# The five blocks of four pieces moved ahead of the last three experts' first blocks

**Trace summary.** The page is one execution under the profiler, slowest core; times in us unless marked ns, Lnnn a source line. Parts: engine busy times, 40 slices in busy tenths (PEclk is TensorE's granted clock), DMA queues, the critical chain, the costliest instruction groups (busy, mean ns, idle before and its releaser), DMA issues.

```text
span 250.8 us, 5202 instructions
## 1 busy us (share of the span) xinstructions
PE 225.2 (90%) x1561; PEld 179.2 (71%) x1561; DVE 180.1 (72%) x639; ACT 110.6 (44%) x312; POOL 116.2 (46%) x139
## 2 busy tenths in 40 slices
PE   0689999999999999999999999888789999999930
PEld 0434767787977977868968879775389999997510
DVE  2734388989999999999988889886526656655430
ACT  2035453545436247147246272550056766665410
POOL 1322244344133267266353486847106676757460
PEclk9998699999999999999999999999999999999995
DMA  6999999999800002002011394223585676664210
GB/s 145 308 329 359 350 246 354 348 334 295 277 2 3 1 34 96 0 33 97 0 64 66 110 309 170 91 100 128 169 236 148 184 204 172 205 205 124 68 30 13
DMA packets 30973, 40.16 MB, mean 160 GB/s; under 512 B 3929, under 2 KB 26080, under 8 KB 30936
## 3 DMA queue, kind: packets, MB, share of 16 engines
q1 hardware_dynamic: 27704, 31.31, 43.1%
q0 software_dynamic: 3232, 8.41, 9.3%
HBM read 24.80 MB, written 16.22 MB: 164 GB/s over the span
## 4 chain that ended last, share of the span: by engine, by line
PE 58%; DVE 11%; issue 11%; DMA 6%; POOL 4%; SPq 4%; ACT 3%; ACTq 0%; POOLq 0%; DVEq 0%
PE bank L743 12%; PE bank L832 8%; PE bank L786 7%; PE bank L764 6%; PE bank L852 5%; POOL out L677 4%; DMA out<-tok 3%; PE bank L773 3%; PE bank L750 3%; SPq L547 3%; PE bank L804 2%; PE bank L704 2%; DMA w_gu<-in_L_wmod 1%; PE bank L794 1%; DMA tok<-sorted_rows 1%
## 5 line engine op out<-in xcount | busy, mean ns | idle before, releaser
L677 POOL DMA_INDIRECT out<-tok x37 | 36.5, 988 | 31.1 <-DVE tok L1682 19.7
L614 POOL TENSOR_TENSOR arena<-arena 128x512 f32<-128x512 f32 x16 | 20.3, 1267 | 46.7 <-issue 36.9
L628 POOL DMA_INDIRECT sorted_rows<-tok,pos_all x32 | 32.0, 1002 | 11.3 <-issue 8.1
L743 PE MATMUL bank<-arena,late 128*128 128x512 f32 x64 | 35.5, 664 | 1.2 <-ACT arena L1098 0.9
L1017 PE MATMUL bank<-tok,w_gu 128*128 128x128 f32 x256 | 33.9, 276 | 0.9 <-ACT tok L1304 0.9
L832 PE MATMUL bank<-late 128*128 128x256 f32 x128 | 32.7, 380 | 0.0
L1017 PEld LDWEIGHTS bank<-tok,w_gu 128*128 128x128 f32 x256 | 31.1, 192 | 1.3 <-ACT tok L1304 0.8
L1671 DVE TENSOR_TENSOR tok<-tok,bank 128x256 f32<-128x256 f32 x37 | 15.6, 421 | 22.9 <-PE bank L1049 11.6
L1413 DVE TENSOR_TENSOR arena<-bank,tab 128x512 f32<-128x512 f32 x32 | 21.7, 678 | 7.2 <-PE bank L743 7.1
L786 PEld LDWEIGHTS bank<-arena 128*128 128x128 f32 x160 | 21.3, 191 | 7.2 <-issue 6.5
L764 PE MATMUL bank<-arena 128*128 128x128 f32 (+3 forms) x64 | 23.7, 456 | 0.3 <-ACT arena L1109 0.3
(11 more groups left out here) (166 smaller groups left out, 438.6 us busy)
## 6 DMA issues: line engine op xcount, KB each, us to landing
sorted_rows<-w_gu SPq DMA_DIRECT2D x1, 6352.5 KB, 24.9
tok<-sorted_rows SPq DMA_DIRECT2D x32, 192.5 KB, 3.2
w_gu<-in_L_ffn_routed_gate_w SPq DMA_DIRECT2D x4, 1024.0 KB, 13.2
w_gu<-in_L_ffn_routed_up_w SPq DMA_DIRECT2D x4, 1024.0 KB, 11.8
tok<-in_L_attn_x SPq DMA_DIRECT2D x8, 256.0 KB, 5.3
sorted_rows<-sorted_rows SPq DMA_DIRECT2D x20, 48.1 KB
tok<-sorted_rows SPq DMA_DIRECT2D x20, 48.1 KB
out<-tok POOLq DMA_INDIRECT x37
```

What stands on the lines that cost most here:

```text
L614: nc.gpsimd.tensor_tensor(qkt[:, b.k % 2, m], rope_parts[:, 2 * m], rope_parts[:, 2 * m + 1], ALU.add).then_inc(rot_done, 1)
L628: nc.gpsimd.indirect_dma_start(out=sorted_rows, out_offset=bass.IndirectOffsetOnAxis(ap=pos_all[:, b.k, j:j + 1], axis=0), in_=tok[:, b.k, ...
L677: nc.gpsimd.indirect_dma_start(out=out_rows, out_offset=bass.IndirectOffsetOnAxis(ap=rows_in[:, o.k % RING, C_NUM:C_NUM + 1].bitcast(I32), ...
L743: nc.tensor.matmul(to[:, :], w_qk[:, n], ht[:, b.k % 2], start=True, stop=True).then_inc(full, 1)
```

**Starting point.**

| | us |
|---|---|
| time, median of 3 runs | 251.62 |
| profiled execution, its own time | 252.57 |
| its span | 250.8 |
| TensorE busy in the span | 225.2 (90%) |
| TensorE busy in the 47.3 us from 181.6 to 228.9 (blocks 0 to 31) | 46.41 |
| step of TensorE in blocks 4 to 31, from one turning of rows to the next | 1.45 |
| longest idle time of TensorE in blocks 29 to 36 ahead of the last products | 0.50 |
| last matmul ends | 241.7 |

**Task.**

```python
logits = x @ gate_w
topk_ids = jnp.argmax(logits, axis=-1)
scores = jax.nn.sigmoid(jnp.max(logits, axis=-1))[:, None]
sorted_x = (x * scores)[jnp.argsort(topk_ids)]
tokens_per_expert = jnp.zeros((E,), jnp.int32).at[topk_ids].add(1)
g = _grouped_mm(sorted_x, routed_gate_w, tokens_per_expert)
u = _grouped_mm(sorted_x, routed_up_w, tokens_per_expert)
d = _grouped_mm(jax.nn.silu(g) * u, routed_down_w, tokens_per_expert)
routed_out = d[jnp.argsort(order)]
...
x = x + gb * (shared_out + routed_out)
```

**Modification.** Blocks 29 to 33 become the blocks of pieces, and blocks 34 to 36 the first blocks of experts 29 to 31. A helper tells which kind a block is and which expert a first block belongs to; every engine's waits and buffers follow the new order. SyncE issues the loads of blocks 27 and 28 behind the last tail write, then waits for all the tail writes, then issues the 20 loads of pieces, then the loads of the last three first blocks. The number of loads, matmuls, copies and stores stays the same; ScalarE's weight copies stay in blocks 1 to 30.

```diff
@@ -44,6 +44,9 @@
 PARTS = [0, E + 5, E + 12, BLOCKS]
+
+QUADS = PARTS[1] - E
+FIRST_QUAD = E - 3
 BLOCKS_PER_LOAD = 8
@@ -439,9 +442,19 @@
         def in_range(b, n):
             return 0 <= b.k < n
+        def of_pieces(k):
+
+            return FIRST_QUAD <= k < FIRST_QUAD + QUADS or k >= PARTS[1]
+
         def overflow(b):
-            return b.k - E
+
+            return b.k - FIRST_QUAD if b.k < PARTS[1] else b.k - E
+
+        def expert_of(b):
+
+
+            return b.k if b.k < FIRST_QUAD else b.k - QUADS
         def pieces_in(end):
@@ -450,7 +463,7 @@
         def landed_rows(b):
-            return sum(16 * (1 if k < E else PIECES) for k in range(b.k % RING, b.k + 1, RING))
+            return sum(16 * (PIECES if of_pieces(k) else 1) for k in range(b.k % RING, b.k + 1, RING))
         def row_starts(engine, rows, b, n):
@@ -527,34 +540,38 @@
                     o = b + -RING
                     sp.wait_ge(unsorted[o.k % 4], o.turn(4, 16, 16))
-            def load_first(e):
-
-                room_for(At(e))
-                sp.dma_start(rows_in[:, e % RING], sorted_rows[(E - e) * P:(E - e + 1) * P, :]
-                             ).then_inc(rows_in_s[e % RING], 16)
+            def load_first(b):
+
+                e = expert_of(b)
+                room_for(b)
+                sp.dma_start(rows_in[:, b.k % RING], sorted_rows[(E - e) * P:(E - e + 1) * P, :]
+                             ).then_inc(rows_in_s[b.k % RING], 16)
-            def load_overflow(first, end):
-
-                sp.wait_ge(tails_kept, 16 * pieces_in(end))
-                for k in range(first, end):
-                    room_for(At(k))
-                    for m, row in enumerate(row_starts(mybir.EngineType.SP, first_row, pieces_in(k), PIECES)):
-                        sp.dma_start(rows_in[m * PIECE:(m + 1) * PIECE, k % RING], sorted_rows[bass.ds(row, PIECE), :]
-                                     ).then_inc(rows_in_s[k % RING], 16)
-
-            for e in range(E):
-                load_first(e)
-                if e == TAILS_FROM - 1:
+            def load_pieces(b):
+
+                room_for(b)
+                o = overflow(b)
+                for m, row in enumerate(row_starts(mybir.EngineType.SP, first_row, PIECES * o, PIECES)):
+                    sp.dma_start(rows_in[m * PIECE:(m + 1) * PIECE, b.k % RING], sorted_rows[bass.ds(row, PIECE), :]
+                                 ).then_inc(rows_in_s[b.k % RING], 16)
+
+            for k in range(PARTS[1]):
+                if of_pieces(k):
+                    if k == FIRST_QUAD:
+                        sp.wait_ge(tails_kept, 16 * PIECES * QUADS)
+                    load_pieces(At(k))
+                    continue
+                load_first(At(k))
+                if k == TAILS_FROM - 1:
                     sp.wait_ge(expert_done, EXPERT_STEPS)
-                n = e - (TAILS_FROM - 1)
-                if 0 <= n < pieces_in(PARTS[1]):
+                n = k - (TAILS_FROM - 1)
+                if 0 <= n < PIECES * QUADS:
                     blank_tails(n, n + 1)
-            load_overflow(E, PARTS[1])
@@ -1011,10 +1031,10 @@
                 if b.k >= 3:
                     pe.wait_ge(c_act, b.count(1, -2))
                 to = RU[b.k % 3]
-                if b.k < E:
+                if not of_pieces(b.k):
                     for n in range(2 * FC):
-                        last = nc.tensor.matmul(to[:, n * P:(n + 1) * P], w_gu[:, b.k, n * P:(n + 1) * P], rows_t[:, b.k % 2],
+                        last = nc.tensor.matmul(to[:, n * P:(n + 1) * P], w_gu[:, expert_of(b), n * P:(n + 1) * P], rows_t[:, b.k % 2],
                                                 start=True, stop=True)
                     last.then_inc(c_gfull, 1)
@@ -1034,19 +1054,19 @@
                     pe.wait_ge(c_aout, o)
                 for ch in range(FC):
                     last = nc.tensor.transpose(RA[:, ch * P:(ch + 1) * P],
-                                               r_act[:, b.k % 2, ch * P:(ch + 1) * P], ident)
+                                               r_act[:, o % 2, ch * P:(ch + 1) * P], ident)
                 last.then_inc(c_afull, 1)
             def expert_down(b):
-                if b.k < E:
+                if not of_pieces(b.k):
                     pe.wait_ge(c_act, b.count(1, 1))
                 else:
                     pe.wait_ge(c_aout, overflow(b) + 1)
                 if b.k >= 2:
                     pe.wait_ge(c_mul, b.count(1, -1))
                 for ch in range(FC):
-                    if b.k < E:
-                        last = nc.tensor.matmul(RD[b.k % 2][:, 0:D], r_act_t[:, b.k % 3, ch], w_down[:, b.k, ch],
+                    if not of_pieces(b.k):
+                        last = nc.tensor.matmul(RD[b.k % 2][:, 0:D], r_act_t[:, b.k % 3, ch], w_down[:, expert_of(b), ch],
                                                 start=(ch == 0), stop=(ch == FC - 1))
                         continue
                     for rows, w in pieces_of(b, 2 * F + ch * D, D):
@@ -1058,17 +1078,17 @@
                 if in_part(b + 1):
                     rows_turned(b + 1)
                 if in_part(b):
-                    if b.k < E and b.k % 8 == 0:
-
-                        pe.wait_ge(s_down_w[b.k // 8], 16)
-                    if b.k == E:
+                    if not of_pieces(b.k) and expert_of(b) % 8 == 0:
+
+                        pe.wait_ge(s_down_w[expert_of(b) // 8], 16)
+                    if b.k == FIRST_QUAD:
                         pe.wait_ge(expert_done, EXPERT_STEPS)
-                    if b.k >= E and (b.k - max(E, part_start())) % BLOCKS_PER_LOAD == 0:
+                    if of_pieces(b.k) and (b.k - max(FIRST_QUAD, part_start())) % BLOCKS_PER_LOAD == 0:
                         experts_of(b.k)
@@ -1667,7 +1687,7 @@
                         if overflow(b) >= 2:
                             dve.wait_ge(c_afull, overflow(b) - 1)
-                        dest = r_act[:, b.k % 2]
+                        dest = r_act[:, overflow(b) % 2]
                     V.tensor_tensor(dest, r_silu[:, b.k % 2], RU[b.k % 3][:, F:2 * F], ALU.mult).then_inc(c_act, 1)
                 o = b + -2
```

More of the change, by code:

```diff
@@ L568, in _ @@
                         blank_tails(k, min(k + 4, pieces_in(PARTS[n + 1])))
-                    load_overflow(PARTS[n], PARTS[n + 1])
+                    sp.wait_ge(tails_kept, 16 * pieces_in(PARTS[n + 1]))
+                    for k in range(PARTS[n], PARTS[n + 1]):
+                        load_pieces(At(k))
                     landed(PARTS[n + 1])
@@ L989, in experts_of @@
             def experts_of(k):
-                first, end = pieces_in(k), pieces_in(min(k + BLOCKS_PER_LOAD, part_end()))
+                first = PIECES * overflow(At(k))
+                end = min(first + PIECES * BLOCKS_PER_LOAD, pieces_in(part_end()))
                 _, values = nc.values_load_multi_w_load_instructions(
@@ L1070, in block_step @@
                     expert_down(b + -2)
-                if in_part(b + -1) and (b + -1).k >= E:
+                if in_part(b + -1) and of_pieces((b + -1).k):
                     act_turned(b + -1)
@@ L1269, in copies @@
             def copies(b):
-                if b.k < E:
+                if b.k < PARTS[1]:
                     piece, rest = divmod(b.k - SPARES_FROM, 2)
@@ L1286, in copies_for @@
             def copies_for(o):
-                if SPARES <= o < overflow(At(part[1])):
+                if SPARES <= o < part[1] - E:
                     experts_of_pieces(o)
@@ L1297, in block_step @@
                     for n in range(SPARES_AHEAD):
-                        copies_for(overflow(b) + 1 + n)
+                        copies_for(overflow(b + 1) + n)
                 n = b + 1
@@ L1311, in block_step @@
                 o = b + -1
-                if in_part(o) and o.k >= E:
+                if in_part(o) and of_pieces(o.k):
                     act.wait_ge(c_afull, overflow(o) + 1)
```

**Predicted.** TensorE sets the pace with SyncE's issuing close behind; late piece loads stall it. 4.6 us later less 1.1 at the end, net about +3.4, taken as +3.3 for a possibly sooner start: 254.9 us, range 252.9 to 256.4.

**Effect.** Change in run time: +2.0%.

The changed kernel takes 256.4 us (median of 8 runs) against 251.9 us; the ratio to the kernel before is 1.0199, 95% interval 1.016 to 1.0238, so it is 2% slower, about 5.0 us. Its first trace is of the one slow execution among the eight (260.14 us, left out of the ratio), which lost 1.8 us before the stage of the blocks began.

What follows compares the result with a forecast made beforehand.

Steps and rivals of the forecast that it cites:

- TensorE would stall at the first blocks of pieces: At block 29: four pieces come at 224.5 us or after, while TensorE turns its rows at 222.89, so it stalls.
- The forecast of the last up-projection: Block stage: blocks 31 to 36 follow the awaited landing, about 9.2 us against 4.1; less 0.5 earlier start, 4.6 us later.
- The anchor of that sum: Block 32's pieces, the fourth block of pieces, land at about 232.5 us, against 233.02 before; later blocks are counted from there.
- how much sooner the loads start: SyncE's 20 piece loads start at about 219.3 us, not 219.78, held by the last tail write's landing; 0.5 us gained.
- the step that failed: Kernel's end: last up-projection to last store takes 5.2 us instead of 6.35, as a plain last block needs no turning; 1.1 less.
- its other term, 4.6 us: Block stage: the last up-projection starts later, 5.1 us more behind the awaited landing less the 0.5 us earlier start.
- The strongest case that the prediction named for the other side: Tails land in under 2 us, nothing stalls; 0.5 us wait and 1.1 at the end saved: 250.0 us; chance of faster 0.07.

**Why the prediction was wrong in size and right in direction.**

**The measured outcome and its main cause.** Moving the five blocks of four pieces ahead of the last three first blocks made the kernel 2% slower, from 251.9 to 256.4 us. The main cause is that the pieces' rows are wanted before SyncE's loads of them can have landed: with the tail writes' row numbers read four at a time, which takes 15 table reads off SyncE's queue and changes nothing else, the loads start 3.8 us earlier, no piece is waited for, the last matmul ends 4.1 us sooner, and the new order took 253.05 us, ratio 1.0022 instead of 1.0199. The rest is a longer end: the last three blocks are now full ones whose stores follow each other at GpSimd's own pace, and the last of them is slow to land.

**Direction and cause: right.** The prediction held that SyncE's issuing is close behind TensorE, that the three plain blocks had hidden it, and that TensorE would stall at the first blocks of pieces, block 29 above all. Two traces were taken of the changed kernel. The first has waits of 0.57, 0.51 and 1.54 us at blocks 29, 30 and 33; in the second block 29's pieces come just in time and only block 30 is waited for, 0.80 us. The forecast of the last up-projection was 4.6 us later; it starts 4.2 us later in the second trace of the change and 4.9 in the first, counted from the stage's start.

**The anchor of that sum: wrong in detail.** The prediction let everything hang on the landing of the fourth block of pieces (now block 32) at 232.5 us, taking 3.24 us for a load's landing and 0.5 us for how much sooner the loads start. In the second trace a load of pieces lands 1.95 us behind its issue and the last tail write 2.33 us behind its own; the loads start 1.6 us sooner than before the change (36.7 against 38.3 us from the stage's start), and 0.3 us sooner in the first trace (38.0). The fourth block is not waited for in either. What stood in its place were costs that the prediction did not name: 1.46 us in which TensorE read expert numbers, exposed because its queue no longer ran ahead of the matmuls, and in the second trace about 1 us of products at a lower clock after the idle times (the step from the turning of block 31 to that of block 32 took 3.0 us, against 1.97 in the first trace, where the clock stayed up). That the total came near the forecast is partly luck.

**The end: the step that failed.** The prediction gave 1.1 us back there, because a plain last block needs no turning of its product: 5.2 us from the last up-projection's start to the last store instead of 6.35. TensorE's part of it came, and more: last up-projection to last matmul 3.1 us instead of 4.7. But the time to the last store's issue is 5.9 us against 6.1, since GpSimd's stores start 1.29 us apart and cannot follow three blocks that end together, and the last store then lands 5.3 us behind its issue instead of 2.4. From the last up-projection's start to the end of the span the new order needs 0.7 us more (14.4 against 13.7), where 1.1 us less was forecast. These 1.8 us are what the sum missed: its other term, 4.6 us, measured 4.2, so the two give +4.9 us in the traces. The forecast terms give +3.5 us (4.6 less 1.1; the text has 3.4) and were set to +3.3. The ratio puts the time at 256.6 us from the 251.6 of before, just past the range's top of 256.4.

**What the end hung on.** Before the change TensorE ended the span: it needed 8.75 us behind its last matmul for the branches over the two conditional parts (blocks 37 and on, skipped for these inputs), and the last store landed inside that time. The prediction treated the last store as the end and left out what follows it. GpSimd's closing instruction ends 6.7 us behind the issue of the last store, in four traces of four kernels, where that store lands 2.2 to 2.6 us behind its issue; so before the change it ended 0.6 us ahead of TensorE's branches. With the new order the last store is issued 2.9 us behind the last matmul instead of 1.5, lands late, and the closing instruction ends 8.2 us behind its issue: it now ends the span. The late landing goes with the code of the skipped branches. The store is in flight when two 16 KB blocks of code are fetched, and one of its packets starts 0.05 us before a code packet ends and takes 0.89 us instead of 0.20, the same in four traces of kernels with this end. With the two conditional parts left out of the program, so that nothing is fetched there, the store landed 2.2 us behind its issue, the span ended 9.8 us behind the last matmul instead of 11.3, and the kernel took 255.9 us. The Trainium skill, "DMA: Bandwidth & Descriptors", section "Queues, rings and completion order", says that a DMA engine goes round its queues a whole packet at a time; by that rule a store's packet can stand behind a code packet, and the slow packet's start agrees. The records do not name the DMA engine of a packet, so that the two shared one is inferred from these times.

**The order alone.** With the tail writes' row numbers read four at a time in both kernels, the new order took 253.05 us and the old one 252.21. Their intervals overlap, so a cost of 0.8 us is not clear of the noise. With only one first block behind the pieces the kernel took 252.74 us, ratio 1.0024, with the last matmul 2.5 us sooner and the time behind it 2.1 us shorter than with three; this gives SyncE two blocks' more time and leaves one full block at the end, so it does not part the two. The strongest case that the prediction named for the other side, pieces in time and 250.0 us, can be judged by the new order with row numbers read four at a time: the pieces were in time, and it is 253 us. The last matmul came 1.4 us sooner than before the change, and the time behind it, 11.7 us against 9.0, took this back and more.

**How the 2% divide, and what stays open.** By the traces the late loads cost 4.1 us (last matmul at 62.9 us with them and 58.8 without), the order itself with the row numbers read four at a time brings TensorE's last matmul 1.4 us forward (58.8 against 60.2), and the time behind the last matmul grows by 2.3 us: together the 4.9 us of the traces, rounding apart. The timed runs put the loads at about 4.4 us. Each of these figures is of one trace, and single runs spread by over 1 us. How the stalls divide among waits, exposed read and clock is open, as it differed between traces. Reading the expert numbers eight blocks earlier gave times from 255.4 to 260.8 us, which decide nothing; in its trace, of an execution of 260.0 us, the wait for the fifth block of pieces became 2.42 us, and the granted clock was 0.50 for 3.4 us behind it.

**What to carry to other kernels.**

Before work is moved forward in an order, ask of the queue that feeds it when it can have issued the loads: an engine that shows no waits may be one or two blocks from them, and the same 15 table reads that cost nothing measurable in the old order (ratio 1.0003 without them) cost 4 us in the new one. Where an engine's queue ran ahead of its work, a read of 1.5 us on it cost nothing here; behind the first wait it cost 1.46 us. At the end of a kernel find the engine that ends last, skipped branches and closing instructions included, before a gain on another one is booked.

**What the runs showed of the hardware.**

- A skipped conditional part cost TensorE 3.5 us (the first) and 5.0 us (the second), while the other engines' branches over the same parts took 0.04 to 0.07 us. 16 KB code packets of 1.0 to 2.5 us are in the records beside them, and the two that come with the branches are gone when the parts are left out.
- One 4 KB packet of the last store took 0.89 us instead of 0.20 in each of four traces, starting 0.05 us before a 16 KB code packet ended; the store landed 5.3 to 5.7 us behind its issue, against 2.2 to 2.6 where none was slow.
- GpSimd's closing instruction ended 6.7 us behind the issue of its last store in four traces, and 8.2 to 8.6 us in the four where that store landed late.
- A read of five register values took 1.5 us on TensorE's queue; one of four or one took 0.3 to 0.5 us on SyncE's.
- After an idle time of 2.42 us TensorE's granted clock was 0.50 for 3.4 us, that is 1.2 GHz instead of 2.4; after 1.54 us in another trace it stayed at 1.00. Idle times of 0.80 and 1.46 us with one matmul between them were followed by 3.4 us at 0.50 in the second trace of the change, and 0.51 and 1.43 us, much the same, by none in the first. The Trainium skill, "TensorE: Matmul & The Clock Gate", Part 1, says that the lower rate is the default and that activity releases it; the runs agree as far as that the clock fell behind idle times and was back at 1.00 while the products went on.
